# Mixture-of-experts lists that run on over both image sets: 39 tiles in place of 46

## The chip, the cores and the metric

One Trainium2 chip, one of its cores. The metric is device microseconds (us) of one execution of the whole program, given as the median of several runs.

## The reference, cut to what matters

Sixteen images of 256 tokens with 128 channels pass through a shifted-window attention layer, a full attention layer per image, and a mixture of experts. The change touches only the last:

```python
# t: 4096 tokens x 128
n = _ln_t(t)
logits = einsum(n, router_w) + router_b              # 8 experts
topk_val, topk_idx = top_k(logits, 2)
weights = softmax(topk_val)                          # 2 per token
h1, h2 = split(einsum(n, fc1_w) + fc1_b)             # per expert, 256 each
y = einsum(silu(h1) * h2, fc2_w) + fc2_b             # per expert, 128
t = t + sum over the two chosen experts of weight * y
```

The kernel computes only the two chosen experts per token: 2 x 4096 rows in all.

## The kernel before, in words

**Stages.** `pipeline` (L402) runs steps i = -2 to 21. In step i every engine works on several images at once, one per stage: stage X takes image i + 2, and the later stages G, A, M, Bm, T, R, L, K take images i + 1, i, i - 1 and so on down to i - 6. R makes the normalized tokens, L the router's logits, K the token's place in its expert's list. A step has eight slots n = 0 to 7, and each engine's program goes through them in order. In steps 18 to 21 the early stages have run out of images; step 18 still has the last of the attention, steps 19 to 21 have only R, L and K (21 only K).

**Lists.** For each image POOL writes its rows (token, weight, token number) to the DRAM tensor `slots` with four indirect DMAs (`scatter`, L643), at the places that K worked out. Each expert has a region there, cleared with zeros beforehand. There are two sets: images 0 to 11 (`SPLIT` = 12) and images 12 to 15. The second set's lists begin afresh, at an offset in the region (`ebase2`, and a memset of `ahead` at image 12).

**Tiles.** A tile is 256 rows of one expert. Set 0 has up to 31 tiles, set 1 up to 15; all 46 are always run, the last ones on empty rows. DVE finds each tile's expert and first row in `table(s, part)` (L1005), one part in each slot of the step in which the set's last image is at K (step 17 for set 0, step 21 for set 1), and which rows are real in `use_of_tiles` (L1058). A tile t then goes like this: SP gathers its rows (`gather`, L495; six buffers, so tile t waits for `yo` of tile t - 6); PE turns them (L1376), DVE copies them to `xs` (L1086), PE makes the two hidden halves (L1383), ACT the silu (L793), DVE the product `act` (L1094), PE the output (L1395), ACT adds a bias (L801), PE turns it back (L1405), DVE weights it to `yo` (L1113) and makes the row numbers `dst` (L1105, L1108), and POOL writes it to the DRAM tensor `ysl` with two indirect DMAs (`rows_depart`, L628). `yo` and `dst` have three buffers (`YB`): DVE makes `dst` of tile t only when the rows of tile t - 3 have landed (`rows_out`, L1099). ACT also copies each tile's weights (L784). The stages of neighbouring tiles overlap: DVE's `tile(t)` (L1116) copies tokens t + 1, makes `dst` of t - 2, `act` of t and `yo` of t - 2.

**Order.** The order is written out by hand on each engine. `BESIDE` (L57) puts tiles into slots: tiles 0 to 2 into step 18, eight into each of steps 19, 20 and 21; `IN_STEPS` = 27 tiles run there, and tiles 27 to 45 in a loop after the pipeline. In each slot an engine first does the stages' work and then the tile (PE does the hidden halves first). On POOL, `departures` (L606) puts the scatters of images 13 to 15 into slots 2 to 6 of steps 19 to 21, ahead of the slot's `rows_depart`.

**Joining.** Output group g is 512 tokens: its first and second choices are read back from `ysl` (`first_choices` on SP, L561; `second_choices` on ACT, L943), added to the residual (`join`, L1127) on DVE, with POOL adding the second choices of the even groups of set 1 (L765), and SP writes the result (L571). Groups 0 to 5 hold set 0's tokens. They are loaded while tiles 37 to 42 run (`JOIN_FIRST` = 36), joined in DVE's tiles 39 to 44, and written afterwards; groups 6 and 7 follow when all tiles' rows have landed.

Of the kernel before, what the change touches and what calls it, by code (L numbers as in the profile page):

```python
# [6 lines left out]
B, C = 16, 128  # L7
TOK = 256
# [15 lines left out]
TS = 256  # L24
NS = TS // 128
REGION = NTOK
NULL_ROW = E * REGION
# [8 lines left out]
SET_TILES = (most_tiles(SPLIT), most_tiles(B - SPLIT))  # L36
SET_FIRST = (0, SET_TILES[0])
NT = sum(SET_TILES)
# [3 lines left out]
XB = 6  # L42
# [105 lines left out]
def hybrid_kernel(nc, x_tok, x_ch, w0, wo0, bo0, pos, mask, ident_d, gmat_d, sel_d, iota_d,  # L148
# [5 lines left out]
    with ctx:  # L154
# [33 lines left out]
        upto = sb("upto", [128, E, E])  # L188
        tile_n = sb("tile_n", [128, SET_TILES[0]])
# [7 lines left out]
        ebase2 = sb("ebase2", [128, E])  # L197
# [47 lines left out]
        tiles_e = sb("tiles_e", [128, E])  # L245
        sums_e = sb("sums_e", [128, E, E])
        ends_e = sb("ends_e", [128, E])
        past = sb("past", [128, SET_TILES[0], E])
        pastn = sb("pastn", [128, SET_TILES[0], E])
        of_e = sb("of_e", [128, NT])  # L250
        begun = sb("begun", [128, NT])
        within = sb("within", [128, NT])
        first_row = sb("first_row", [128, NT])
        own = sb("own", [128, SET_TILES[0], E])
        ownn = sb("ownn", [128, SET_TILES[0], E])
        left = sb("left", [128, NT])
# [73 lines left out]
        def bank(name):  # L330
# [47 lines left out]
        y_in = [sem(f"y_in{n}") for n in range(1 + (B - SPLIT) * TOK // GRP)]  # L378
        o_dma = sem("o_dma")
        e_w, e_x, e_xT, e_h1, e_h2, e_sil, e_gat, e_y, y_ev, y_T, y_w, e_dst, o_one, o_even, o_odd = (  # L380
            sem(n) for n in ("e_w", "e_x", "e_xT", "e_h1", "e_h2", "e_sil", "e_gat", "e_y", "y_ev", "y_T", "y_w",
                             "e_dst", "o_one", "o_even", "o_odd"))
# [26 lines left out]
        def rows_landed(eng, s):  # L409


            for b in range(YB):
                eng.wait_ge(y_dma[b], 16 * NS * len(range(b, SET_FIRST[s] + SET_TILES[s], YB)))

        def lists_landed(eng, s):


            for p in range(RBUFS):
                eng.wait_ge(slot_dma[p], 4 * 16 * len(range(p, (SPLIT, B)[s], RBUFS)))

        SET_GROUPS = (range(0, SPLIT * TOK // GRP), range(SPLIT * TOK // GRP, NGRP))

        def loaded(g):


            return (0, 32 * len(SET_GROUPS[0])) if g in SET_GROUPS[0] else (g - len(SET_GROUPS[0]) + 1, 32)

        def joined(eng, g):


            if g in SET_GROUPS[0]:
                eng.wait_ge(o_odd, g + 1)
            elif g % 2:
                eng.wait_ge(o_odd, len(SET_GROUPS[0]) + sum(k % 2 for k in range(len(SET_GROUPS[0]), g + 1)))
            else:
                eng.wait_ge(o_even, sum(1 - k % 2 for k in range(len(SET_GROUPS[0]), g + 1)))

# [19 lines left out]
        def _(sp):  # L457
# [45 lines left out]
            def iteration(i, X, G, A, M, Bm, T, R, L, K):  # L503
# [15 lines left out]
                if L is not None and K is not None and K.j == SPLIT:  # L519
                    sp.wait_ge(t_drow, 1)  # L520
                    lists_landed(sp, 0)
                    for t in range(XB):
                        gather(t)
                for n in range(8):
# [36 lines left out]
            def first_choices(s):  # L561

                rows_landed(sp, s)
                for g in SET_GROUPS[s]:
                    sp.dma_start(yc[:, 0, g, :].rearrange("p (s c) -> p s c", c=C), ysl_v[0, g]).then_inc(y_in[loaded(g)[0]], 16)

            def results(s):

                for g in SET_GROUPS[s]:
                    joined(sp, g)  # L570
                    sp.dma_start(out_v[g], yc[:, 0, g, :].rearrange("p (s c) -> p s c", c=C)).then_inc(o_dma, 16)  # L571
# [15 lines left out]
        def _(pool):  # L587
# [40 lines left out]
            def rows_depart(t):  # L628

                pool.wait_ge(e_dst, 2 * t + 2)  # L630
# [18 lines left out]
            def iteration(i, X, G, A, M, Bm, T, R, L, K):  # L649
                if X is not None and X.j == GN_FIRST:  # L650
                    group_roots(1)
                if X is not None and X.j == 1:
# [8 lines left out]
                    pool.iota(ebase2[:, :], [[REGION, E]], base=SPLIT * TOK, channel_multiplier=0,  # L661
                              allow_small_or_imprecise_dtypes=True)
                    pool.iota(step_n[:, :], [[TS, MAXT]], base=0, channel_multiplier=0, allow_small_or_imprecise_dtypes=True)
                    pool.iota(tile_n[:, :], [[1, SET_TILES[0]]], base=0, channel_multiplier=0, allow_small_or_imprecise_dtypes=True)
# [3 lines left out]
                    pool.iota(upto[:, :, :], [[1, E], [-1, E]], base=0, channel_multiplier=0,  # L668
# [93 lines left out]
            for g in SET_GROUPS[1]:  # L762
                if g % 2 == 0:
                    pool.wait_ge(o_one, g + 1)
                    pool.tensor_tensor(yc[:, 0, g, :], yc[:, 0, g, :], yc[:, 1, g, :], ALU.add).then_inc(o_even, 1)  # L765
# [3 lines left out]
        def _(a):  # L769
# [8 lines left out]
            def weights(t):  # L778
# [3 lines left out]
                a.wait_ge(t_dexp, 1 if t < SET_FIRST[1] else 2)  # L782
# [956 lines left out]
```

## Time and profile before

| | us |
|---|---|
| median of 3 runs | 677.82 (669.8 to 683.59) |
| profiled execution, its own time | 677.32 |
| its span | 675.5 |
| PE busy | 583.9 (86%) |
| DVE busy | 455.4 (67%) |
| ACT busy | 422.8 (63%) |
| POOL busy | 406.4 (60%) |

How to read the rows further down. Times are us from the span's start. A timeline row has the start, the duration, the engine, the line, the operation with out<-in tiles and shapes, the count, and in brackets the idle time of the engine before it with what ended it. An engine named SPq or ACTq issues DMAs. A windows row has the stretch, its length, each engine's busy time with the count of instructions, PE's granted clock as a share of 2.4 GHz (0.50 is 1.2 GHz), the mean busy share of the 16 DMA engines, and GB/s. A chain row has the start and length of a piece of the chain that ended last. A DMA row ends with the median time from issue to landing.

### The profile page before, as it was taken

The numbers are of one execution on the slowest core, as the hardware profiler recorded it, in microseconds if no ns is written. First come the engines' busy times: TensorE is split into PE (matmuls) and PEld (weight loads), VectorE is DVE, ScalarE is ACT, GpSimd is POOL, SyncE is SP. The second block draws the span as 40 slices with busy tenths as digits, with TensorE's granted clock in tenths as the row PEclk, the third lists the DMA queues.
The fourth block names the chain that finished last, engine by engine and source line by source line (L and its number), as shares of the span: only waits on it lengthen the run. The fifth ranks groups of instructions, "written<-read, shape, count | busy, mean of one in ns | idle before, by whom it ended". The sixth has DMA issues, their size and how long they took to land.

```text
span 675.5 us, 18517 instructions
## 1 busy us (share of the span) xinstructions
PE 583.9 (86%) x6394; PEld 478.1 (71%) x6394; DVE 455.4 (67%) x1376; ACT 422.8 (63%) x943; POOL 406.4 (60%) x518
## 2 busy tenths in 40 slices
PE   3787889999989999999998898988989999899850
PEld 3566677777778777777777687766668788787640
DVE  3544677778777788787887867866636567665651
ACT  2454587787776877877777858544456566566430
POOL 5656755545555676676676755643526777765470
PEclk9787999999998999999999979999999999999895
DMA  7320322422413324224234132324623333335443
GB/s 203 95 88 1 87 71 83 126 43 87 125 28 112 64 91 129 56 102 130 51 104 112 52 116 55 103 60 105 198 57 87 88 92 96 88 96 186 143 142 97
DMA packets 56867, 64.96 MB, mean 96 GB/s; under 512 B 13315, under 2 KB 49923, under 8 KB 56259
## 3 DMA queue, kind: packets, MB, share of 16 engines
q1 hardware_dynamic: 50198, 50.52, 27.8%
q0 software_dynamic: 4992, 10.30, 4.5%
q10 hardware_dynamic: 1584, 2.95, 1.3%
q8 instruction: 53, 0.87, 0.6%
q14 instruction: 40, 0.32, 0.1%
HBM read 36.67 MB, written 29.56 MB: 98 GB/s over the span
## 4 chain that ended last, share of the span: by engine, by line
PE 43%; DVE 15%; issue 11%; POOL 10%; DMA 7%; ACT 7%; SPq 5%; ACTq 0%; DVEq 0%; POOLq 0%
PE pSA L1383 4%; PE pOA L1383 4%; PE pM L1395 4%; DMA q<-qst 3%; PE pTB L1504 3%; PE pOA L1545 3%; PE pG L1354 3%; PE pSA L1493 2%; POOL pa L717 2%; ACT ptb L883 2%; DVE mxb L1228 2%; PE pM L1563 2%; DVE mxa L1267 2%; DMA ysl<-yo,dst 2%; PE pOB L1522 2%
## 5 line engine op out<-in xcount | busy, mean ns | idle before, releaser
L633 POOL DMA_INDIRECT ysl<-yo,dst x92 | 90.6, 984 | 50.3 <-DVE yo L1113 27.3
L717 POOL TENSOR_TENSOR pa<-pa,mxa 128x512 f32<-128x512 f32 x64 | 66.7, 1042 | 83.2 <-DVE mxa L1267 83.0
L883 ACT ACTIVATE ptb<-pTB 128x512 f32<-128x512 f32 x128 | 76.6, 598 | 48.4 <-PE pTB L1504 48.3
L725 POOL TENSOR_TENSOR pa<-pa,rca 128x512 f32<-128x512 f32 x64 | 66.8, 1044 | 60.0 <-DVE rca L1287 58.3
L1277 DVE TENSOR_REDUCE sma<-pa 128x8 f32<-128x512 f32 x64 | 43.8, 684 | 54.5 <-ACT pa L879 54.5
L645 POOL DMA_INDIRECT slots<-rec,slot x64 | 64.6, 1009 | 15.5 <-issue 14.2
L911 ACT ACTIVATE pta<-pTA 128x512 f32<-128x512 f32 x64 | 38.9, 608 | 37.2 <-PE pTA L1586 36.3
L879 ACT ACTIVATE pa<-pa 128x512 f32<-128x512 f32 x64 | 40.5, 632 | 27.6 <-POOL pa L717 27.5
L1228 DVE TENSOR_REDUCE mxb<-pSB 128x2 fp32r<-128x512 f32 x64 | 43.7, 683 | 19.8 <-PE pSB L1469 19.0
L1504 PE MATMUL pTB<-q,kbd 100*128 100x256 f32 x256 | 55.6, 299 | 0.7 <-ACT ptb L883 0.7
L1383 PE MATMUL pOA<-xs,ws 128*128 128x256 f32 x184 | 48.2, 385 | 4.8 <-ACT sil L793 2.9
L842 ACT ACTIVATE v<-pG 64x256 f32<-64x256 f32 x120 | 45.3, 378 | 10.2 <-PE pG L1348 8.9
L1383 PE MATMUL pSA<-xs,ws 128*128 128x256 f32 x184 | 48.0, 383 | 4.2 <-DVE act L1094 4.2
L1228 DVE TENSOR_REDUCE mxb<-pSA 128x2 fp32r<-128x512 f32 x64 | 43.9, 685 | 11.1 <-PE pSA L1469 10.6
L1086 DVE COPY xs<-pG 128x256 f32<-128x256 f32 x46 | 19.5, 423 | 46.4 <-PE pG L1376 46.4
L801 ACT ACTIVATE yt<-pM,ws 128x256 f32<-128x256 f32 x46 | 21.8, 473 | 45.8 <-PE pM L1395 45.8
L1395 PE MATMUL pM<-act,ws 128*128 128x256 f32 x184 | 48.3, 386 | 0.5 <-DVE act L1094 0.5
L1545 PEld LDWEIGHTS pOA<-pta,v 128*64 128x64 f32 x1024 | 35.5, 139 | 18.4 <-issue 12.0
L1504 PEld LDWEIGHTS pTB<-q,kbd 100*128 100x128 f32 x256 | 43.1, 193 | 6.8 <-issue 1.8
L1586 PE MATMUL pTA<-ident,pa 128*128 128x128 f32 x256 | 41.3, 285 | 7.5 <-POOL pa L725 7.4
L1545 PE MATMUL pOA<-pta,v 128*64 128x64 f32 x1024 | 44.3, 229 | 1.9 <-ACT pta L911 1.5
L784 ACT ACTIVATE ws<-fw 128x773 f32 x46 | 38.9, 848 | 10.8 <-ACT yt L801 10.2
(224 smaller groups left out, 1742.6 us busy)
## 6 DMA issues: line engine op xcount, KB each, us to landing
slots<-sel_dram SPq DMA_DIRECT2D x16, 1040.0 KB
kbd<-kst SPq DMA_DIRECT2D x128, 48.0 KB, 2.2
q<-qst SPq DMA_DIRECT2D x64, 96.0 KB, 2.2
xt<-slots SPq DMA_DIRECT2D x46, 130.0 KB, 2.2
xch<-x_ch_dram SPq DMA_DIRECT2D x4, 512.0 KB, 7.1
xt<-x_tok_dram SPq DMA_DIRECT2D x16, 128.0 KB, 2.3
xch<-t SPq DMA_DIRECT2D x16, 128.0 KB, 6.1
fw<-f_dram SPq DMA_DIRECT2D x1, 2048.0 KB, 10.8
```

What stands on the lines that cost most here:

```text
L633: pool.indirect_dma_start(ysl, bass.IndirectOffsetOnAxis(ap=dst[:, t % YB, n:n + 1], axis=0), yo[:, t % YB, n, :], None).then_inc(y_dma[t ...
L645: pool.indirect_dma_start(slots, bass.IndirectOffsetOnAxis(ap=slot[:, J.j % RBUFS, k, s:s + 1], axis=0), rec[:, J.j % RBUFS, s, k, :], Non ...
L717: pool.tensor_tensor(pa[:, u, :, :], pa[:, u, :, :], mxa[:, u % 2, :].unsqueeze(2).to_broadcast([128, 8, WIN]), ALU.subtract).then_inc(sa_ ...
L725: pool.tensor_tensor(pa[:, u, :, :], pa[:, u, :, :], rca[:, b, :].unsqueeze(2).to_broadcast([128, 8, WIN]), ALU.mult).then_inc(sa_nrm, 1)
L842: last = a.activation(v0[WIN * half_:WIN * half_ + WIN, J.par, 2 * pr + w, :, :, half_, :], projection(J, value_use(pr))[WIN * w:WIN * w + ...
L883: a.activation(ptb[:, h % PTBUFS, :, :], pTB[:, :].rearrange("p (a b) -> p a b", a=2), ACT.Exp).then_inc(st_exp, 1)
L1228: v.tensor_reduce(mxb[:, Bm.par, n // QUAD, n % 2, r:r + 2], bank[:, :].rearrange("p (a k) -> p a k", a=2), AX.X, ALU.max, negate=True).th ...
L1277: v.tensor_reduce(sma[:, b, :], pa[:, u, :, :], AX.X, ALU.add).then_inc(sa_sum, 1)
L1383: mm = pe.matmul(bank[:, c * TS:(c + 1) * TS], ws[:, t % STG, w], xs[:, t % 2, :], start=True, stop=True)
L1395: mm = pe.matmul(pM[:, 0:TS], ws[:, t % STG, w], act[:, t % 2, c, :], start=(c == 0), stop=(c == 1))
L1504: mm = pe.matmul(pTB[:, kc * TOK:(kc + 1) * TOK], kbd1[J.par][0:MROW + QUAD, h // 2, h % 2, kc * 128:(kc + 1) * 128], q1[0:MROW + QUAD, J. ...
L1545: mm = pe.matmul(pOA[WIN * jj:WIN * jj + WIN, w * WIN:(w + 1) * WIN], v0[:, J.par, w, jj, u, :, :].rearrange("p a d -> p (a d)"), pta[:, u ...
```

## The change

The set's border goes out of the lists. An expert's list runs on from image 11 to image 12, so `ebase2` and the memset go. After image 11 the table (`whole_tiles`, eight parts in step 17) lists only tiles that are already full: at least 17 of them exist (`FULL`). The 22 others (`REST`) are placed by `other_tiles` in step 21 from the final counts: first the remaining tiles that hold any row of images 0 to 11, then the new ones, over 16 parts (8 experts, old and new) in place of 8. Together `NT` is 39. Full tiles need no validity masks, so their `dst` is one copy. `BESIDE` puts 3 tiles into step 18 and four into each of steps 19 to 21, in slots 0, 2, 4, 6. Tiles 15 and 16 follow the pipeline; then PE runs 12 products that keep it busy (`GATHER_AWAKE`), and tile 17's tokens are turned and copied at a place of their own. SP gathers tiles 17 to 38 only after the second table and all lists. Groups 0 to 5 are read back when 31 tiles' rows have landed, by SP behind its last gather and by ACT behind its last tile, and all eight groups are joined and written at the end.

The diff, cut to its core:

```diff
-SET_TILES = (most_tiles(SPLIT), most_tiles(B - SPLIT))
-SET_FIRST = (0, SET_TILES[0])
-NT = sum(SET_TILES)
+NT = most_tiles(B)
+FULL = -(-(TOPK * TOK * SPLIT - E * (TS - 1)) // TS)
+REST = NT - FULL
+OLD = most_tiles(SPLIT)
...
-IN_STEPS = 27
-JOIN_FIRST = 36
-JOIN_LAG = 3
-BESIDE = {18: (5, 6, 7), 19: range(8), 20: range(8), 21: range(8)}
+IN_STEPS = 15
+GATHER_AWAKE = 12
+BESIDE = {18: (5, 6, 7), 19: (0, 2, 4, 6), 20: (0, 2, 4, 6), 21: (0, 2, 4, 6)}
...                                                       # SP
                     for t in beside(i, n):
-                        if XB <= t + XB - 2 < SET_TILES[0]:
+                        if XB <= t + XB - 2 < FULL:
                             gather(t + XB - 2)
...
-            for t in range(IN_STEPS + XB - 2, NT):
-                if t == SET_FIRST[1]:
-                    sp.wait_ge(t_drow, 2)
-                    lists_landed(sp, 1)
+            sp.wait_ge(t_drow, 2)
+            lists_landed(sp, B)
+            for t in range(FULL, NT):
                 gather(t)
-                if t == JOIN_FIRST + XB - 2:
-                    first_choices(0)
-            results(0)
-            first_choices(1)
-            results(1)
+            rows_landed(sp, OLD)
+            first_choices(OLD_GROUPS)
+            rows_landed(sp, NT)
+            first_choices(NEW_GROUPS)
+            for g in range(NGRP):
+                sp.wait_ge((o_even, o_odd)[g % 2], g // 2 + 1)
+                sp.dma_start(out_v[g], ...)
...                                                       # POOL
-            for g in SET_GROUPS[1]:
-                if g % 2 == 0:
+            for g in range(0, NGRP, 2):
...                                                       # ACT
             for t in range(IN_STEPS, NT + 1):
                 tile(t)
-                if t == JOIN_FIRST:
-                    second_choices(0)
-            second_choices(1)
+            rows_landed(a, OLD)
+            second_choices(OLD_GROUPS)
+            rows_landed(a, NT)
+            second_choices(NEW_GROUPS)
...                                                       # DVE
+            def other_tiles(part):
+                wide = [128, REST, 2 * E]
...
+                if part == 3:
+                    v.tensor_tensor(past[:, :, :], tile_n ..., over_parts(ends), ALU.is_ge)
+                    v.tensor_tensor(shift[:, :, :], base[:, :, :], parts[:, :, :], ALU.add)
+                    v.tensor_reduce(of_part[:, :], past[:, :, :], AX.X, ALU.add)
+                    v.tensor_tensor(shift[:, :, :], shift[:, :, :], ends[:, :, :], ALU.subtract)
...
             def rows_out(t):
                 v.wait_ge(x_dma[t % XB], 16 * (t // XB + 1))
                 wait(v, y_dma[t % YB], 16 * NS * (t // YB))
-                wait(v, e_dst, 2 * t)
+                if t < FULL:
+                    v.tensor_copy(dst[:, t % YB, :], xt2[:, t % XB, :, C + 1].bitcast(u32))
+                    return
...
             for t in range(IN_STEPS, NT + 2):
                 tile(t)
-                if JOIN_FIRST + JOIN_LAG <= t < JOIN_FIRST + JOIN_LAG + len(SET_GROUPS[0]):
-                    join(t - JOIN_FIRST - JOIN_LAG)
-            for g in SET_GROUPS[1]:
+                if t == FULL - 1:
+                    tokens(FULL)
+            for g in range(NGRP):
                 join(g)
...                                                       # PE
+                if t == FULL - 1:
+                    for _ in range(GATHER_AWAKE):
+                        pe.matmul(pOB[:, 0:128], ones[:, :], ones[:, :], start=True, stop=True)
+                    turn_tokens(FULL)
```

`other_tiles` has 30 DVE operations in its eight parts: seven on 22 x 16 = 352 columns, two on 256, two on 128, the others on 44 or fewer.

## Rows read from the trace of the kernel before

**Rows 1.** Windows by stage: us, busy us (count) of each engine, clock, DMA share, GB/s.
```profile
506.10:531.80 25.70, 25.70 (x141) 21.88 (x140) 17.40 (x73) 17.00 (x36) 17.53 (x20) 1.00 0.32 89
531.80:558.80 27.00, 25.35 (x136) 21.46 (x136) 16.21 (x66) 16.97 (x34) 20.79 (x29) 1.00 0.32 90
...
649.40:675.50 26.10, 2.20 (x12) 1.30 (x9) 5.34 (x13) 0.95 (x2) 8.61 (x9) 0.62 0.30 91
```
**Rows 2.** DVE's timeline, one `act` per tile: tiles 3, 17, 28, 36, 45.
```profile
507.99 0.88 DVE L1094 SCALAR_TENSOR_TENSOR act<-pSA,ws,sil 128x256 f32<-128x256 f32 x2
...
554.32 0.88 DVE L1094 SCALAR_TENSOR_TENSOR act<-pSA,ws,sil 128x256 f32<-128x256 f32 x2
...
591.07 0.88 DVE L1094 SCALAR_TENSOR_TENSOR act<-pSA,ws,sil 128x256 f32<-128x256 f32 x2
...
615.32 0.88 DVE L1094 SCALAR_TENSOR_TENSOR act<-pSA,ws,sil 128x256 f32<-128x256 f32 x2
...
649.44 0.88 DVE L1094 SCALAR_TENSOR_TENSOR act<-pSA,ws,sil 128x256 f32<-128x256 f32 x2
```
**Rows 3.** DVE's timeline where steps 17 and 18 begin (`ahead`).
```profile
462.46 0.15 DVE L1161 TENSOR_TENSOR ahead<-ahead,both 128x8 bf16<-128x8 bf16 x1
...
482.11 0.06 DVE L1159 MEMSET ahead<- 128x4 uint32 x1
```
**Rows 4.** POOL's timeline: first two row writes, `rec` copies, last scatter.
```profile
506.93 0.95 POOL L633 DMA_INDIRECT ysl<-yo,dst  x1 [8.12 <-DVE yo L1113]
508.19 0.96 POOL L633 DMA_INDIRECT ysl<-yo,dst  x1 [0.30 <-issue]
...
533.18 0.75 POOL L744 COPY rec<-tn 128x256 f32<-128x256 f32 x2
...
582.86 0.96 POOL L645 DMA_INDIRECT slots<-rec,slot  x1 [0.30 <-issue]
```
**Rows 5.** DVE's timeline: table operations on 248, 120 and 31 columns.
```profile
482.38 0.41 DVE L1063 TENSOR_TENSOR own<-iota,of_e 128x248 f32<-128x248 f32 x1
...
483.72 0.19 DVE L1071 TENSOR_TENSOR left<-left,within 128x31 f32<-128x31 f32 x1
...
583.21 0.27 DVE L1063 TENSOR_TENSOR own<-iota,of_e 128x120 f32<-128x120 f32 x1
```
**Rows 6.** Chain that ended last: a gather behind six loads; the tail's landings.
```profile
622.91 8.70 DMA xt<-slots
...
657.93 2.24 DMA ysl<-yo,dst
...
660.57 5.24 DMA yc<-ysl
```
**Rows 7.** DMA issues: KB each, median us to landing.
```profile
xt<-slots SPq DMA_DIRECT2D x46, 130.0 KB, 2.2
...
slots<-rec,slot POOLq DMA_INDIRECT x64, 2.5
```
**Rows 8.** Windows, PE alone: us, PE busy (count), clock, DMA share, GB/s.
```profile
492.00:495.00 3.00, 1.33 (x6) 1.00 0.52 140
...
630.00:632.00 2.00, 0.35 (x2) 0.94 0.34 113
632.00:634.00 2.00, 2.00 (x8) 0.50 0.01 5
634.00:636.00 2.00, 2.00 (x9) 0.70 0.00 0
```
**Rows 9.** Timeline of all engines, joining the last two groups.
```profile
664.66 0.69 DVE L1132 TENSOR_TENSOR yc<-yc,xch 128x512 f32<-128x512 f32 x1 [10.15 <-DMA yc<-ysl]
665.43 1.25 POOL L765 TENSOR_TENSOR yc<-yc 128x512 f32<-128x512 f32 x1 [6.54 <-DVE yc L1132]
665.83 1.41 DVE L1132 TENSOR_TENSOR yc<-yc,xch 128x512 f32<-128x512 f32 x1 [0.48 <-DMA yc<-ysl]
```

More of the change, by code:

```diff
@@ L26 @@
 REGION = NTOK
-NULL_ROW = E * REGION
 SPLIT = 12
@@ L244, in hybrid_kernel @@
         over = sb("over", [128, E, MAXT])
[L245 to L256, printed above, removed]
+        below = sb("below", [128, E])
+        whole = sb("whole", [128, E, MAXT])
+        full_e = sb("full_e", [128, E])
+        old_e = sb("old_e", [128, E])
+        new_e = sb("new_e", [128, E])
+        sums = sb("sums", [128, 2 * E, 2 * E])
+        ends = sb("ends", [128, 2, E])
+        made = sb("made", [128, E])
+        base = sb("base", [128, 2, E])
+        parts = sb("parts", [128, 2, E])
+        shift = sb("shift", [128, 2, E])
+        rows_e = sb("rows_e", [128, 2, E])
+        past = sb("past", [128, REST, 2 * E])
+        pastn = sb("pastn", [128, REST, 2 * E])
+        of_part = sb("of_part", [128, REST])
+        second = sb("second", [128, REST])
+        beyond = sb("beyond", [128, REST])
+        begun = sb("begun", [128, REST])
+        within = sb("within", [128, REST])
+        first_row = sb("first_row", [128, REST])
+        own = sb("own", [128, REST, 2 * E])
+        ownn = sb("ownn", [128, REST, 2 * E])
+        left = sb("left", [128, REST])
         valid = sb("valid", [128, NT, NS])
@@ L407, in pipeline, with rows_landed, lists_landed @@
                     after(i)
-        def rows_landed(eng, s):
+        def rows_landed(eng, tiles):
             for b in range(YB):
-                eng.wait_ge(y_dma[b], 16 * NS * len(range(b, SET_FIRST[s] + SET_TILES[s], YB)))
-        def lists_landed(eng, s):
+                eng.wait_ge(y_dma[b], 16 * NS * len(range(b, tiles, YB)))
+        def lists_landed(eng, images):
             for p in range(RBUFS):
[L419 to L436, printed above, removed]
+                eng.wait_ge(slot_dma[p], 4 * 16 * len(range(p, images, RBUFS)))
+        OLD_GROUPS, NEW_GROUPS = range(0, SPLIT * TOK // GRP), range(SPLIT * TOK // GRP, NGRP)
         def slots_cleared(J):
@@ L1003, in _, with whole_tiles @@
             v.tensor_scalar(later[:, :], laterf[:, :], 0.0, None, ALU.is_gt).then_inc(z_order, 1)
-            def table(s, part):
-                k, tiles = 17 * s, slice(SET_FIRST[s], SET_FIRST[s] + SET_TILES[s])
-                some = slice(0, SET_TILES[s])
-                wide = [128, SET_TILES[s], E]
+            first, rest = slice(0, FULL), slice(FULL, NT)
+            some = slice(0, E)
+            def whole_tiles(part):
+                wide = [128, FULL, E]
                 if part == 0:
-                    last = (SPLIT, B)[s] - 1
-                    v.wait_ge(q_a1, last + 1)
-                    v.tensor_tensor(total[:, :], ahead[:, 1, :], both[:, last % 2, 1, :], ALU.add).then_inc(t_tot, 1)
-                    if s == 0:
-                        v.wait_ge(z_pool, 6)
-                        v.tensor_scalar(upto[:, :, :], upto[:, :, :], 0.0, None, ALU.is_ge).then_inc(z_order, 1)
+                    v.wait_ge(q_a1, SPLIT)
+                    v.tensor_tensor(total[:, :], ahead[:, 1, :], both[:, (SPLIT - 1) % 2, 1, :], ALU.add).then_inc(t_tot, 1)
+                    v.wait_ge(z_pool, 6)
+                    v.tensor_scalar(upto[:, :, :], upto[:, :, :], 0.0, None, ALU.is_ge).then_inc(z_order, 1)
@@ L1308, in iteration @@
                                         ALU.is_equal).then_inc(q_top, 1)
-                    if K is not None and K.j == SPLIT - 1 and n < 7:
-                        table(0, n)
+                    if K is not None and K.j == SPLIT - 1:
+                        whole_tiles(n)
                     if K is not None and K.j == SPLIT and n == 1:
-                        use_of_tiles(0)
+                        left_of_old()
                     if K is not None and K.j == SPLIT and n == 4:
@@ L1319, in iteration @@
                     if K is not None and K.j == B - 1 and n > 0:
-                        if n < 7:
-                            table(1, n)
-                        else:
-                            use_of_tiles(1)
+                        other_tiles(n)
             def after(i):
```

250 lines of the change are left out of this document (155 added, 95 removed).

## The prediction

> **What bounds the kernel now.** I read the windows by stage first, then DVE's and POOL's timelines of the tile stretch, then the chain. In steps 19 and 20 PE is busy 25.7 of 25.7 us and 25.4 of 27.0, DVE and ACT some 17 of 26 [rows 1]: the tiles set the pace and PE sets the tiles. From tile 28 to 36 eight tiles take 24.25 us, 3.03 us each, PE without a gap [rows 2]. Behind PE stands POOL: an indirect DMA is issued every 1.26 us [rows 4], a tile has two of them (2.52 us), and the scatters of images 13 to 15 go through the same queue. The tail, from the last `act` (649.44) to the end of the span (675.5), is 26.1 us [rows 2], in which PE works 2.2 us [rows 1].
>
> From tile 3 to tile 45 there are 42 steps of `act` in 141.45 us [rows 2]; at 3.03 they would take 127.3. So 14.2 us are stalls: 3.9 up to tile 17 (46.33 for 14 tiles), 3.4 up to tile 28 (36.75 for 11), none up to 36, and 6.85 from 36 to 45 (34.12 for 9). The last piece is the loads of the old groups: in the chain a gather lands 8.7 us after its issue there [rows 6], against a median of 2.2 [rows 7].
>
> **What the change removes.** Seven tiles, 46 to 39. The tile loops are fixed at `NT`, empty tiles run like full ones, so the seven are gone whatever the data: 7 x 3.03 = 21.2 us where PE sets the pace. That the change does not do what it says can be left out for this reason.
>
> **Up to tile 17 (a loss).** Nothing differs until step 19: the table for the first tiles ends one slot later, in slot 7 of step 17, some 0.5 us into the work that stands around 482 [rows 3], and what the first gathers wait for is the scatters of image 11, on POOL, not the table. `left_of_old` (5 small operations) replaces `use_of_tiles` (7). The new `upto` iota and the lost `ebase2` run in the prologue on POOL, beside the wait for input; at worst 0.5 us each way.
>
> Steps 19 to 21 now hold four tiles each, 12.1 us of PE, so PE no longer sets their length. I walked through the three queues in program order with the durations of before. POOL is what is left: from the first row write at 506.93 [rows 4] it has to issue 24 row writes (tiles 0 to 11) and 12 scatters (three images) before tile 11's rows are out, 36 x 1.26 = 45.4 us; two sets of `rec` copies (0.75 each [rows 4], and the token numbers), three `mine`, two `both` and a root, about 4 us; and some 2 us of waits for DVE's `yo`, as the first rows of step 19 are written almost as they come. That is 51 us: tile 11's rows are issued by 558.1 and land 2.24 later [rows 6], at 560.3. DVE's `dst` of tile 14 waits for that landing (three buffers), and behind it on DVE stand `act` of tile 16, `yo` of tile 14 and the copy of tile 17's tokens.
>
> The other path to tile 17 ends at about the same time. The 30 table operations cost, at 0.41 us for 248 columns and 0.27 for 120 [rows 5], some 0.52 for each of the seven on 352 columns, and about 0.2 for a small one (0.19 for 31 columns [rows 5]): 9 us against 5 for the old table, in slots where DVE's slack of 1.2 us per tile no longer hides all. The first rows come out of it near 554. The last four scatters stand before tile 11's rows on POOL, so they are issued by 555.6, land 2.5 later [rows 7], and the first gather, which SP holds behind both waits, lands 2.2 after that [rows 7], near 560.5. SP has nothing else in its queue there. PE's 12 products on 128 columns are worth six of 256, of which a tile has six in its 3.03 us, so under 2.6 us, and they run inside this wait. After it come two transposes, the copy, the hidden halves: `act` of tile 17 at about 565.3, where before it was 554.32 [rows 2]. Loss: 11.0 us. Bounds: below, PE alone (14 x 3.03 = 42.4 from 507.99, and 3 us for the break) gives 553.4, loss -0.9; above, steps as long as step 17, which has no tiles and the attention beside it, 482.11 - 462.46 = 19.65 us [rows 3], three of them 59 against the 50.5 walked, loss 19.5. I stay at 11.0, since POOL's sum is made of single durations.
>
> **Tile 17 to the last tile (the gain).** Before: 649.44 - 554.32 = 95.1 us for 28 tiles [rows 2]. After: 21 x 3.03 = 63.7, as no load stands before a gather on SP and POOL's 2.52 per tile is under 3.03. Gain 31.5: the seven tiles, 21.2, and the 10.25 us of stalls behind tile 17. SP's loads of the old first choices still fall into the last tiles, 1.5 MB where before there were 3; they can delay row writes, which have 6 us of slack by the three buffers. Bounds: 0, and the 6.85 measured before [rows 2]. I take 0.
>
> **The tail.** The old groups' joins lose their cover. Before, 10.7 us passed from the last `act` to the last landing (657.93 + 2.24 [rows 6]), with POOL late by the joins beside it; without them 9.5 (8 to 10.7). ACT issues its six old loads only after its last tile, about 2.5 us behind the last `act`; they run while the last rows go out, and the old joins, 9 DVE operations of 0.69 [rows 9], or 1.41 where POOL adds beside them [rows 9], run while the four new loads land (5.24 [rows 6]). The rest stays as it was, 15.3 us from the last landing to the end. What has no cover is six results of 256 KB that go out beside the new loads: between 0 and 5.24 (the new loads landing twice as late [rows 6]); I take 1.5, as the loads are issued first. The Trainium skill (DMA: Bandwidth & Descriptors, Issuing engines are not separate DMA queues) says that DMAs of the several issuing engines share the same 16 DMA engines and interleave, so SP and ACT add no rate; by that alone I would take the 5.24 and a sum higher by 3.7. The trace agrees as far as the gather of 8.7 us beside those loads goes. Tail: 9.5 + 15.3 + 1.5 = 26.3, against 26.1.
>
> **Sum.** 11.0 - 31.5 + 0.2 = -20.3; the span goes from 675.5 to 655.2. The profiled execution took 677.32, 0.5 under the median of 677.82, so the time to be measured is 677.82 - 20.3 = 657.5, say 658.
>
> **Rivals.**
> *The steps do not shrink.* K's chain over DVE, PE and POOL keeps its length, 19.65 us a step [rows 3]. For it speaks that the chain of eight slots is the same; against it that step 17 carries attention work on DVE and PE. 8.5 us more: 666.
>
> *The tail and the last tiles are not covered.* The loads cost what they did before (6.85) or the results push the new loads (5.24 in place of 1.5): 661 to 669, at the middle 664.
>
> *POOL does not bind.* Scatters and rows wait less than walked, and PE paces steps 19 to 21: up to 11.9 less; halfway 652.
>
> *Slower: PE's clock falls.* With four tiles in a step PE works about two thirds of the time. The granted clock held at 1.00 in a stretch where PE was busy 1.33 of 3 us, and went to 0.50, that is 1.2 GHz, in the stretch behind one in which PE was busy 0.35 of 2 us, with 0.70 in the next [rows 8]. In my walk PE idles for up to 2.3 us at a time, more like the first. A tile at 1.2 GHz costs PE up to 6.06 us, against 4.1 us per tile in the walk; held over the 14 tiles up to 17 that is 27 us, and the time 685. The point from which it turns slower is some ten of those tiles at the lower level; if it also stays for the 22 behind, it is far over 2% slower. The Trainium skill (TensorE: Matmul & The Clock Gate, HAM oscillation — how this bites in real kernels) describes a kernel whose matmul bursts are parted by DMA waits and that starts each burst at the low clock; by that rule this rival is the case, at 685. The trace shows one such fall, after the one long stall [rows 8].
>
> **How the numbers follow.** Forecast 0.60, steps 0.16, tail 0.11, POOL 0.07, clock 0.06. A measurement of this kernel tells about 2% from no change: under 664.3 is faster, over 691.4 slower. Under 664.3 fall 0.54 of the forecast, all of POOL's, half of the tail's and 0.04 of the steps': 0.70. Slower: half of the clock's, 0.03. The rest, 0.27, is the same. The range reaches from POOL's case to that of the steps with its runs' spread (669.8 to 683.59 before), 649 to 671; it leaves out the clock and the far ends.
>
> **What would show it.** 156 hidden matmuls per bank in place of 184; `act` of tile 17 near 565 and of tile 38 near 629; steps 19 to 21 of 14 to 20 us; POOL with hardly a gap from 523 to 558; PE's clock at 1.00 from 506 to 630; last rows landed near 638; eight joins in the last 20 us. I am wrong on the first term if POOL stands idle in steps 20 and 21, on the second if the tiles behind 17 are not 3.03 us apart, on the third if the last landing is more than 17 us from the end.

## The result and the profile after

The changed kernel takes 657.18 us (median; 653.04 to 659.75), the kernel before 678.34 beside it on the same chip: a ratio of 0.9726, with a 95% interval from 0.9668 to 0.9785. That ratio is 18.6 us of the 678.34. Some executions run slower, at a lower granted clock: ratios here are of fast executions alone, medians of all, and one profile, that of e10 below, is of a slow one, in which the clock is 1.00 from `act` 3 on. The profiled execution took 659.75 us, with a span of 657.6. The page of it begins so, and its matmul groups have the count that was named:

```profile
span 657.6 us, 18076 instructions
...
PE 568.5 (86%) x6306; PEld 465.9 (71%) x6306; DVE 444.0 (68%) x1323; ACT 409.2 (62%) x915; POOL 395.9 (60%) x506
...
L1444 PE MATMUL pOA<-xs,ws 128*128 128x256 f32 x156 | 41.1, 386 | 8.4 <-issue 4.0
```

PE is busy 15.4 us less than before (583.9), ACT and POOL 13.6 and 10.5 less. I read three stretches from DVE's `act` rows, as before [rows 2]: tiles 3, 17 and 38, the last. DVE's timeline of the changed kernel, with the two waits ahead of tile 17:

```profile
512.78 0.88 DVE L1160 SCALAR_TENSOR_TENSOR act<-pSA,ws,sil 128x256 f32<-128x256 f32 x2
...
563.13 0.17 DVE L1170 COPY dst<-xt 128x2 uint32<-128x2 uint32 x1 [4.08 <-DMA ysl<-yo,dst]
...
567.12 0.42 DVE L1152 COPY xs<-pG 128x256 f32<-128x256 f32 x1 [2.32 <-PE pG L1437]
...
567.53 0.87 DVE L1160 SCALAR_TENSOR_TENSOR act<-pSA,ws,sil 128x256 f32<-128x256 f32 x2
...
630.68 0.88 DVE L1160 SCALAR_TENSOR_TENSOR act<-pSA,ws,sil 128x256 f32<-128x256 f32 x2 [0.59 <-ACT sil L779]
```

| us | before | forecast | after |
|---|---|---|---|
| `act` 3 to 17 (the run-up) | 46.33 | 57.3 | 54.75 |
| `act` 17 to the last | 95.12 | 63.7 | 63.15 |
| last `act` to the end | 26.06 | 26.3 | 26.92 |
| `act` 3 to the end | 167.51 | 147.3 | 144.82 |

The three terms have the signs that were worked out: a loss of 8.4 (11.0 forecast), a gain of 32.0 (31.5), a tail longer by 0.9 (0.2). From `act` 3 on the changed kernel gains 22.7 us in these two profiles; by the ratio of whole times it is 18.6. The windows show what each stretch is made of; first steps 19, 20 and 21 and the tail (as [rows 1]), then the run-up and all tiles behind it:

```profile
510.70:524.25 13.55, 13.55 (x79) 11.87 (x78) 9.90 (x45) 9.24 (x20) 9.01 (x11) 1.00 0.30 84
524.25:539.65 15.40, 13.12 (x70) 10.70 (x69) 8.11 (x37) 8.41 (x17) 12.29 (x17) 1.00 0.32 83
539.65:557.30 17.65, 15.47 (x82) 12.71 (x80) 14.44 (x59) 10.83 (x21) 13.95 (x18) 1.00 0.25 72
630.70:657.60 26.90, 2.64 (x14) 1.70 (x12) 14.95 (x21) 0.95 (x2) 13.43 (x12) 0.64 0.62 195
...
512.78:567.53 54.75, 48.98 (x271) 41.17 (x270) 35.44 (x146) 29.94 (x59) 42.09 (x52) 1.00 0.32 88
...
568.00:632.00 64.00, 63.61 (x336) 54.78 (x334) 38.23 (x128) 42.73 (x84) 40.66 (x44) 1.00 0.36 107
```

Behind tile 17 PE works 63.61 of 64.00 us: no stall is left. In the run-up it works 48.98 of 54.75 us. The same window of before, between its `act` rows of tiles 3 and 17, reads:

```profile
507.99:554.32 46.33, 44.68 (x243) 38.09 (x242) 29.45 (x124) 29.20 (x59) 33.65 (x41) 1.00 0.31 90
```

So the loss of 8.4 is 4.3 us of more PE work and 4.1 us of more idling. The chain of waits says what the end of the run-up hangs on, and what the tail hangs on:

```profile
558.28 2.37 DMA slots<-rec,slot
...
561.52 2.21 DMA xt<-slots
...
563.78 0.44 PE pG L1437 x2
...
639.47 2.31 DMA ysl<-yo,dst
...
642.25 5.24 DMA yc<-ysl
...
647.51 1.30 DVE yc L1201 x2
...
648.84 1.64 DVE yc L1204
```

That is the last scatter, the gather behind it, the two transposes of tile 17; and in the tail the last rows, the new groups' loads (5.24, as in [rows 6]), the last join. POOL's timeline of the run-up: its first row write, the scatters of images 14 and 15, and the row write behind them:

```profile
511.57 0.96 POOL L622 DMA_INDIRECT ysl<-yo,dst  x1 [9.07 <-DVE yo L1182]
...
549.23 1.01 POOL L634 DMA_INDIRECT slots<-rec,slot  x1 [0.17 <-issue]
...
554.33 0.95 POOL L634 DMA_INDIRECT slots<-rec,slot  x1 [0.30 <-DVE yo L1182]
...
558.28 0.95 POOL L634 DMA_INDIRECT slots<-rec,slot  x1 [0.30 <-issue]
559.54 0.96 POOL L622 DMA_INDIRECT ysl<-yo,dst  x1 [0.30 <-issue]
```

From 521.75 to 571.86 it has no gap beyond the 0.3 us between issues.

### The profile page after: what moved, and what is told of

Read it like the earlier page. It is cut to its first block, busy times and chain, and to the rows that moved or that the text cites. A ratio compares the mean times of both kernels' runs of the same rounds, so it can differ in the third digit from the quotient of the medians.

```text
span 657.6 us, 18076 instructions
## 1 busy us (share of the span) xinstructions
PE 568.5 (86%) x6306; PEld 465.9 (71%) x6306; DVE 444.0 (68%) x1323; ACT 409.2 (62%) x915; POOL 395.9 (60%) x506
## 4 chain that ended last, share of the span: by engine, by line
PE 46%; DVE 14%; issue 11%; POOL 10%; ACT 7%; DMA 6%; SPq 4%; ACTq 0%; DVEq 0%; POOLq 0%
PE pOA L1444 4%; PE pSA L1444 3%; PE pM L1456 3%; PE pOA L1606 3%; DMA q<-qst 3%; PE pTB L1565 3%; PE pM L1624 3%; PE pSA L1554 3%; PE pG L1415 3%; ACT ptb L869 2%; PE pOB L1583 2%; DVE mxb L1292 2%; POOL ysl L622 2%; POOL pa L704 2%; PE pTA L1647 2%
## 5 line engine op out<-in xcount | busy, mean ns | idle before, releaser
L869 ACT ACTIVATE ptb<-pTB 128x512 f32<-128x512 f32 x128 | 76.5, 598 | 49.2 <-PE pTB L1565 49.1
L622 POOL DMA_INDIRECT ysl<-yo,dst x78 | 75.4, 967 | 43.3 <-DVE yo L1182 23.7
L634 POOL DMA_INDIRECT slots<-rec,slot x64 | 64.6, 1010 | 15.4 <-issue 14.2
L1292 DVE TENSOR_REDUCE mxb<-pSB 128x2 fp32r<-128x512 f32 x64 | 43.8, 684 | 20.3 <-PE pSB L1530 19.7
L1606 PEld LDWEIGHTS pOA<-pta,v 128*64 128x64 f32 x1024 | 36.0, 140 | 18.6 <-issue 12.4
L1444 PE MATMUL pOA<-xs,ws 128*128 128x256 f32 x156 | 41.1, 386 | 8.4 <-issue 4.0
L1152 DVE COPY xs<-pG 128x256 f32<-128x256 f32 x39 | 16.5, 423 | 43.9 <-PE pG L1437 42.7
L1407 PE MATMUL pG<-xnh,w0h 128*128 128x256 f32 x120 | 39.0, 325 | 5.5 <-ACT v L828 3.7
L1331 DVE TENSOR_REDUCE mxa<-pa 128x8 f32<-128x512 f32 x64 | 43.0, 672 | 0.0
L1444 PE MATMUL pSA<-xs,ws 128*128 128x256 f32 x156 | 41.2, 387 | 0.1
L1456 PE MATMUL pM<-act,ws 128*128 128x256 f32 x156 | 40.2, 380 | 0.4 <-ACT yt L787 0.4
```

The source lines that it names most:

```text
L622: pool.indirect_dma_start(ysl, bass.IndirectOffsetOnAxis(ap=dst[:, t % YB, n:n + 1], axis=0), yo[:, t % YB, n, :], None).then_inc(y_dma[t ...
L634: pool.indirect_dma_start(slots, bass.IndirectOffsetOnAxis(ap=slot[:, J.j % RBUFS, k, s:s + 1], axis=0), rec[:, J.j % RBUFS, s, k, :], Non ...
L869: a.activation(ptb[:, h % PTBUFS, :, :], pTB[:, :].rearrange("p (a b) -> p a b", a=2), ACT.Exp).then_inc(st_exp, 1)
L1292: v.tensor_reduce(mxb[:, Bm.par, n // QUAD, n % 2, r:r + 2], bank[:, :].rearrange("p (a k) -> p a k", a=2), AX.X, ALU.max, negate=True).th ...
L1444: mm = pe.matmul(bank[:, c * TS:(c + 1) * TS], ws[:, t % STG, w], xs[:, t % 2, :], start=True, stop=True)
L1456: mm = pe.matmul(pM[:, 0:TS], ws[:, t % STG, w], act[:, t % 2, c, :], start=(c == 0), stop=(c == 1))
```

## The experiments

My theory: the seven tiles are the gain; the run-up is set by POOL's queue; the old groups' joins cost the tail little. The rivals: the new order itself is faster or slower, DVE or PE sets the run-up, the 12 products or PE's clock matter, the stalls of before merely moved. All stretches below are read as in the table above; medians come from the timed runs, ratios are to the kernel before beside them. The ratio's interval parts only e1, e9 and e11 from the changed kernel's; e2a, e2b, e4, e5 and e8 have two to four runs each.

| run | median us | ratio [95%] | 3 to 17 | 17 to last | tail | 3 to end |
|---|---|---|---|---|---|---|
| e1, 46 tiles | 677.92 | 1.0042 [0.9996, 1.0088] | 55.02 | 85.23 | 27.50 | 167.75 |
| e2a, rows six tiles late | 655.48 | 0.9700 [0.9592, 0.9807] | 55.00 | 63.15 | 27.12 | 145.27 |
| e2b, six buffers alone | 652.50 | 0.9620 [0.9506, 0.9733] | 54.61 | 63.15 | 27.13 | 144.89 |
| e4, no products | 658.39 | 0.9707 [0.9583, 0.9830] | 56.67 | 63.17 | 26.65 | 146.49 |
| e5, no rows early in step 21 | 659.85 | 0.9770 [0.9672, 0.9868] | 53.75 | 63.16 | 27.14 | 144.05 |
| e7, K ahead of the rows | 652.80 | 0.9649 [0.9526, 0.9772] | 50.23 | 63.15 | 27.11 | 140.49 |
| e7 again | 652.82 | 0.9639 [0.9576, 0.9702] | 50.33 | 63.15 | 27.30 | 140.78 |
| after again, beside it | 659.74 | 0.9724 [0.9652, 0.9795] | 54.93 | 63.16 | 27.14 | 145.23 |
| e8, no old groups | 653.90 | 0.9671 [0.9553, 0.9788] | 54.92 | 63.15 | 25.99 | 144.06 |
| e9, before with late joins | 672.67 | 0.9964 [0.9917, 1.0011] | 46.25 | 89.12 | 30.25 | 165.62 |
| e10, row numbers ahead of the table | 654.24 | 0.9654 [0.9603, 0.9704] | 50.34 | 63.27 | 27.67 | 141.28 |
| e11, e10 without products | 649.91 | 0.9587 [0.9544, 0.9629] | 47.84 | 63.27 | 27.44 | 138.55 |

Each stretch repeats to some 0.2 us between profiles of one kernel (e7, after), their sum to 0.4; the time ahead of `act` 3 does not: in these profiles `act` 3 stands between 504.51 and 518.62. So small differences are read from the stretches.

**e1: seven empty tiles added to the changed kernel.**

```diff
-NT = most_tiles(B)
+NT = most_tiles(B) + 7
```

> The changed kernel with NT = 39 + 7, so that 29 tiles follow the second table and the last seven more run on empty rows; nothing else differs. Theory (the gain is the seven tiles that are gone, each 3.03 us, and the stalls of the old order are gone besides): the seven cost 7 x 3.03 = 21.2 us, the time goes from 657 to about 678, tile 17 stays where it is, and the run after the last act is as long as with 39. Rival (the gain comes from the order, not the count, since empty tiles hide behind other work): within 5 us of 657.

DVE's timeline of this run, tiles 17 and 45 (tile 3 at 506.85):

```profile
561.87 0.87 DVE L1160 SCALAR_TENSOR_TENSOR act<-pSA,ws,sil 128x256 f32<-128x256 f32 x2
...
647.10 0.88 DVE L1160 SCALAR_TENSOR_TENSOR act<-pSA,ws,sil 128x256 f32<-128x256 f32 x2
```

28 tiles take 85.23 us, 3.04 each. With 46 tiles the new order is worth nothing: `act` 3 to the end is 167.75 against 167.51. What the stalls of before gave back (95.12 - 85.23 = 9.9) the run-up and the tail took (8.7 and 1.4). The whole gain is the seven tiles: 22.1 us between tile 17 and the last (85.23 - 63.15), 3.15 for each tile, and 21.4 by the two ratios (1.0042 and 0.9726 of 677).

**e2a and e2b: six buffers for `yo` and `dst`; in e2a each tile's rows also leave six tiles later, not three** (the second part of the diff).

```diff
-YB = 3
+YB = 6
...
-                        if t >= 3:
-                            rows_depart(t - 3)
+                        if t >= 6:
+                            rows_depart(t - 6)
```

> Six buffers of yo and dst in place of three, and POOL writes the rows of tile t - 6 in the slot of tile t, in place of t - 3: three row writes of two issues, 7.6 us, leave POOL's queue ahead of the last scatters and go behind them. Theory (POOL's queue sets the stretch up to tile 17): the last scatter is issued earlier, until DVE's table (t_row ends near 555 in the changed kernel) or PE binds; act of tile 17 comes 2.5 to 6 us earlier against the start of step 19 (54.75 us from act 3 to act 17 in the changed kernel), the total 2 to 5 us under 657. Rival (the chain of K's slots over DVE and PE sets it, POOL only keeps up): act 17 within 1 us, total the same.

> Six buffers of yo and dst alone, the order on POOL unchanged. In the changed kernel DVE stands 4.08 us before dst of tile 14, for the rows of tile 11. Theory (two paths end together there, that wait and the gather behind the last scatters): the wait goes, tile 17 moves by less than 1.5 us, since its gather still comes from the scatters on POOL. Rival (the wait for the buffer is the path): act 17 about 3 us earlier.

e2b went as I held: with more buffers `act` 16 comes 47.15 us after `act` 3 in place of 50.48, and tile 17 no sooner, since the gather is what it waits for. e2a did not: six row writes fewer ahead of the last scatter, and this still went out 45.6 us after `act` 3 (550.62), where the changed kernel has 45.5. Its POOL timeline shows where the saving went:

```profile
508.24 0.72 POOL L681 TENSOR_TENSOR rs<-rs,half 128x2 f32<-128x2 f32 x1 [12.30 <-DVE rs L1358]
...
513.99 1.06 POOL L634 DMA_INDIRECT slots<-rec,slot  x1 [4.79 <-DVE slot L1252]
...
550.62 0.96 POOL L634 DMA_INDIRECT slots<-rec,slot  x1 [0.30 <-issue]
```

The rows gone from step 19 left POOL idle there, waiting for K's work on the other engines; from 514 on it was as full as before. A sum of POOL's issues counts what it must do, not when the work arrives.

**e5: no rows in step 21 until slot 6** (six buffers; tiles 8 to 11 leave there, behind the scatters).

```diff
-                        if t >= 3:
+                        if i == 21:
+                            if n == 6:
+                                for k in range(t - 6, t - 2):
+                                    rows_depart(k)
+                        elif t >= 3:
```

> Six buffers of yo and dst, and in step 21 POOL writes no rows until the last scatters are out, then those of tiles 8 to 11 together. The run with all rows three tiles later took load from POOL only in step 19, where POOL stood idle for K (12.3 and 4.8 us), and not from the stretch in which it has no gap; this one does, 7.6 us. Theory (from slot 5 of step 19 on POOL's queue sets K and with it the last scatters): act 3 to act 17 goes from 54.75 to 51 to 52.5 us, where t_row of DVE's table is the next bound; the total 2 to 4 us under the changed kernel. Rival (DVE's table and slots set it): within 1 us of 54.75.

Only 1.0 us, of 2.3 to 3.8 expected. Its POOL timeline, at image 15's first scatter:

```profile
551.30 0.97 POOL L634 DMA_INDIRECT slots<-rec,slot  x1 [4.11 <-DVE slot L1256]
```

The scatters now stood ready to issue and their row numbers were late: DVE makes them in slot 5, behind the table's parts and the tiles, and from POOL's own `mine`, which may stand behind step 20's rows. e7 tries that.

**e7: K ahead of the rows in step 20 too** (e5, and POOL's `rec` copies with their waits one slot earlier, and step 20's rows only in slots 4 and 6).

```diff
-                    if n == 7 and L is not None:
+                    if n == (6 if i > 18 else 7) and L is not None:
...
+                        elif i == 20:
+                            if n in (4, 6):
+                                for k in ((4, 5), (6, 7))[n // 6]:
+                                    rows_depart(k)
```

> As the run without rows in step 21, and besides: in steps 19 and 20 the rec copies go one slot earlier, ahead of the scatters and rows of slot 6, and in step 20 POOL writes no rows before slot 4 (then two tiles' rows there and two in slot 6). In the changed kernel DVE stood 3.02 us for rec and 2.06 us for mine in step 20, and 0.92 and 0.52 in step 21. Theory (K's chain on POOL behind row writes): most of these 6.5 us go as well, act 3 to act 17 in 47 to 49.5 us, the total 5 to 7 us under the changed kernel, about 651. Rival (PE and DVE pace the tiles there): within 1 us of the run without rows in step 21.

> The run that put K ahead of the rows, again on the same chip as the two others: act 3 to 17 about 50.2 us by the profile, the time 4 to 5 us under the changed kernel's if POOL's order of K and rows is worth what the first run showed; by the rival, that the gap there was between chips, within 1 us of it.

> The changed kernel itself beside the two others: act 3 to 17 about 54.75 us, act 17 to 38 63.15, last act to the end 26.9; time about 20 us under the kernel before.

The run-up falls by 4.5 us to 50.23, short of the 47 to 49.5 expected, and by 4.6 when both kernels ran on one chip (50.33 against 54.93). The ratios there differ by 0.0085, some 5.8 us, but their intervals overlap. Of the 4.5 us e5 had 1.0; the other 3.5 come from two moves made together, the copies one slot earlier and the rows of step 20 later, and no run parts them. The windows of steps 19 and 20 of the first e7 run:

```profile
506.25:519.79 13.54, 13.54 (x79) 11.87 (x78) 9.87 (x46) 9.25 (x20) 9.05 (x12) 1.00 0.29 84
519.79:532.16 12.37, 12.37 (x70) 10.78 (x69) 8.59 (x36) 8.18 (x17) 10.01 (x17) 1.00 0.33 92
```

Step 20 is 12.37 us in place of 15.40, and PE is busy in all of it. Two waits remain in the same run, on POOL and on DVE:

```profile
544.11 0.96 POOL L634 DMA_INDIRECT slots<-rec,slot  x1 [1.79 <-DVE slot L1260]
...
554.05 0.17 DVE L1178 COPY dst<-xt 128x2 uint32<-128x2 uint32 x1 [3.57 <-DMA ysl<-yo,dst]
```

**e10 and e11: the row numbers ahead of the table** (e7 with a seventh buffer, tile 7's rows also behind the scatters); **e11 also without the 12 products** (the last two lines). The moved copy is `slot` from `slotf`.

```diff
-                    if K is not None and n == 5:
+                    if K is not None and n == (4 if K.j == B - 1 else 5):
...
-GATHER_AWAKE = 12
+GATHER_AWAKE = 0
```

> On top of the run that put K ahead of the rows: a seventh buffer, tile 7's rows also behind the last scatter, and in step 21 DVE's copy of the row numbers (slot) in slot 4, ahead of the table's parts 4 and later. If DVE's order of table and row numbers is what is left of the run-up (the 1.79 us wait for slot, the 3.57 us wait for tile 8's rows): last scatter issued some 37 us after act of tile 3 (39.6 there), act 3 to 17 about 48 us (50.2 there), the rest unchanged at 63.15 and 27.1, time about 2 us under that run. Rival (the 12 products, the table's end or the landing of the rows bind there already): act 3 to 17 stays within 0.7 us of 50.2 and the time within 1 us of that run.

> The run with the row numbers ahead of the table, without the 12 products. There the last scatter went out 37.4 us after act of tile 3 as meant, but act 17 came no sooner (50.34): PE's two transposes of tile 17 stand right behind the products (562.71 for 2.84 us, then 565.39), and the gather, issued by SP at 559.3, should have landed near 562.3. If the products had become the bound: transposes right behind tile 16's work, act 3 to 17 about 47.8 us, PE's clock stays at 1.00 as it idles under 1 us, the time some 2.5 us under that run. Rival (the gather lands later than I read, behind the row writes): PE waits for it in their place, act 3 to 17 stays at 49.5 to 50.5.

In e10 the last scatter went out 37.4 us after `act` 3 (e7: 39.6), as meant, and DVE's wait for rows was gone (POOL still stood 2.31 us for `slot`, at 552.23), but `act` 17 came no sooner. PE's timeline at that place shows why (tile 16's last work, the products, tile 17's transposes):

```profile
562.49 0.38 PE L1474 MATMUL pTB<-ident,yt 128*128 128x128 f32 x2
562.71 2.84 PE L1731 MATMUL pOB<-ones 128*128 128x128 f32 x24
565.39 0.38 PE L1445 MATMUL pG<-ident,xt 128*128 128x128 f32 x2
```

The transposes stand behind the products with no gap: the tokens lay there and the filler was the wait. In e11 PE goes from the one to the other:

```profile
554.09 0.38 PE L1474 MATMUL pTB<-ident,yt 128*128 128x128 f32 x2
554.30 0.38 PE L1445 MATMUL pG<-ident,xt 128*128 128x128 f32 x2
```

The run-up was expected at 47.8 and is 47.84. This version beats both kernels: 649.91 us, a ratio of 0.9587 whose interval lies clear of the changed kernel's, and 6.3 to 6.7 us under it from `act` 3 on. Its run-up's window has PE busy for 45.20 of 47.84 us; 1.51 of the rest is one wait of PE for ACT's copy of tile 16's weights, at 551.42.

**e4: the changed kernel without the products.**

> The 12 products before tile 17's transposes left out (their result is never read). Theory: they lie inside the wait for the gather (2.84 us from 560.8, the gather lands at 563.7), so the path does not get shorter; PE is idle for about 3 us more, and if its clock falls as it did after the long stall before, the tiles behind run at 0.50 for a few us and tile 20 comes 1 to 3 us later. Rival (the products stand on the path): act 17 up to 2.8 us earlier.

PE's timeline of this run at the break, then its clock in windows there:

```profile
562.34 0.44 PE L1437 MATMUL pG<-ident,xt 128*128 128x128 f32 x2 [2.71 <-DMA xt<-slots]
563.78 1.71 PE L1444 MATMUL pOA<-xs,ws 128*128 128x256 f32 x4 [1.01 <-issue]
```

```profile
561.00:563.00 2.00, 0.44 (x2) 0.20 (x2) 0.99 (x4) 0.11 (x1) 1.62 (x2) 1.00 0.68 163
563.00:565.00 2.00, 1.22 (x4) 1.05 (x5) 0.68 (x3) 0.00 (x0) 1.46 (x2) 0.78 0.60 164
565.00:567.00 2.00, 2.00 (x7) 1.45 (x6) 0.00 (x0) 0.84 (x2) 1.42 (x2) 0.50 0.37 99
567.00:569.00 2.00, 2.00 (x11) 1.80 (x10) 1.33 (x5) 0.45 (x1) 0.96 (x1) 0.86 0.20 66
```

Without the filler PE idles 2.71 us for the gather, the next products run at 0.50 (four in 1.71 us, where they take 1.10 in the changed kernel, at 564.90), and the run-up is 1.9 us longer (1.7 against the second profile). So the products save some 1.9 us where the gather is late (e4 against after) and cost 2.5 where it is not (e10 against e11).

**e8: the old groups neither read, nor joined, nor written.**

```diff
-            rows_landed(sp, OLD)
-            first_choices(OLD_GROUPS)
...
-            for g in range(NGRP):
+            for g in NEW_GROUPS:
```

> Leaves out the reading back, the joining and the writing of output groups 0 to 5 (twelve loads, six of eight joins, six results); only groups 6 and 7 are written. Theory (the old groups lie beside the last rows and the new loads and cost the tail 0 to 1.5 us): from the last act to the end 25.4 to 26.9 us, against 26.9 in the changed kernel. Rival (the uncovered loads and results hold the tail): 19 to 23 us.

The tail falls from 26.92 to 25.99: 0.9 us (1.2 against the second profile, 27.14) for all of the old groups' 3 MB of loads, six joins and 1.5 MB of results.

**e9: the kernel before, with the old groups' loads behind its last gather and all joins at the end.**

```diff
-                if t == JOIN_FIRST + XB - 2:
-                    first_choices(0)
-            results(0)
+            first_choices(0)
             first_choices(1)
+            results(0)
...
```

ACT's loads and DVE's joins are moved likewise.

> The kernel before with only the order of its tail changed to that of the changed kernel: groups 0 to 5 read back by SP behind its last gather and by ACT behind its last tile, joined and written at the end; 46 tiles, two sets of lists. Theory (the 6.85 us of stalls behind tile 36 come from the six loads ahead of SP's gathers and go with them): act 36 to act 45 in 27.3 us in place of 34.1, the tail up to 1.5 us longer, total about 671 against 677. Rival (the stalls only move into the tail): total within 2 us of 677.

Tiles 17 to 45 lose 6.0 us of stalls (95.12 to 89.12), the tail grows by 4.2 (26.06 to 30.25), where at most 1.5 was expected: 1.9 us in all, a ratio whose interval reaches 1. The chain of the tail, with the old joins:

```profile
645.83 5.27 DMA yc<-ysl
...
651.19 0.70 DVE yc L1130
...
651.92 0.69 DVE yc L1133
...
660.49 1.64 DVE yc L1133
```

Here both adds of the six old joins are DVE's, 12 of 0.69 us, and they begin 11.0 us after the last `act`: in this kernel all old groups share one semaphore (`loaded`), so the first join waits for all twelve old loads, the last of them the one at 645.83. The new loads have landed when DVE comes to them. In the changed kernel each pair of groups has a semaphore of its own, the joins begin after 6.4 us (637.04), and POOL does every other group's second add. Moving joins out of the tiles pays little without a tail that hides them.

## Why the prediction held, and where a step missed

**What the change removes** held: 21 steps of `act` at 3.007 us against the 3.03 taken, 156 hidden matmuls per bank, and e1 shows that the seven tiles are the gain.

**Up to tile 17** had the sign and most of the size (11.0 forecast, 8.4 measured); the term was mis-sized in two places and its account of the bound fell short. POOL's sum of 51 us counts 36 whole issues; from the first row write to the start of tile 11's last one (511.57 to 560.80, one issue behind the row at 559.54) it measured 49.2, or 50.5 with that issue's 1.26. The sum itself held, then, but 1.26 us was counted twice: the landing times that I added behind it begin where an issue begins. In the kernel before the issue whose landing takes 2.24 in [rows 6] starts at the same 657.93:

```profile
657.93 0.96 POOL L633 DMA_INDIRECT ysl<-yo,dst  x1 [0.30 <-issue]
```

The first gather landed 50.95 us after `act` 3, not 52.5: 1.55 us, most of it this double count, as without it the same terms give 51.0. From there to `act` 17 I had 4.8 us and it took 3.80: 1.0 us. Together the 2.55 by which the run-up is shorter than forecast.

The step that failed is "12.1 us of PE, so PE no longer sets their length". The four tiles are not all of PE's work there, as R, L and K have products too: step 19 is 13.55 us in which PE is busy throughout (14 to 20 were named), and step 20 is 12.37 of PE alone once POOL's order lets it (e7). e2a and e5 show that POOL's queue is not a plain sum: taking row writes out gave 0 and 1.0 us. By the sign that I named, POOL idle in steps 20 and 21, the term would have stood: a full queue did not show that its length is the bound. What e7 to e11 take out of the changed kernel's 54.75 are 4.5 us by putting K's work ahead of row writes on POOL, and then, with the row numbers ahead of DVE's table, 2.4 by leaving out the products. The 47.84 that is left is 1.5 over before and 2.4 over my lower bound of 45.4. Not run: e7 without the products alone; so how the 2.4 share between the DVE order and the products is open, but e10 shows that the order alone gives nothing.

The table's price held: 0.53 us for 352 columns, where 0.52 was worked out from [rows 5]. Its end came sooner: `t_row` at 555.06 is 42.3 us behind `act` 3, where the 554 of the forecast is 46.0 behind. DVE's timeline:

```profile
547.42 0.53 DVE L1092 TENSOR_TENSOR past<-tile_n,ends 128x352 f32<-128x352 f32 x1
...
555.06 0.20 DVE L1126 TENSOR_SCALAR t_row<-first_row 128x22 int32<-128x22 f32 x1
```

"12 products ... run inside this wait" held for the changed kernel (e4) and no longer where the wait is shorter (e10). By their row they took 2.84 us in e10, as in the changed kernel (560.82), not under 2.6.

**Tile 17 to the last** held: 63.15 against 63.7, and the 0 taken for the old loads beside the last tiles; of the bounds 0 and 6.85 the lower one.

**The tail** held in its sum (26.92 against 26.3), with other parts: the last landing stands 11.1 us after the last `act` (641.78), where 9.5 was taken and 10.7 was the upper bound, so POOL's rows did not go out sooner without the joins beside them. When the last `act` runs, POOL is only at the rows of tile 35; from there to tile 38 it makes eight issues without a gap, to 639.47, and the last needs 2.31 to land. The first of them:

```profile
630.35 0.96 POOL L622 DMA_INDIRECT ysl<-yo,dst  x1 [0.81 <-DVE dst L1177]
```

From the last landing to the end it is 15.8 (16.8 forecast). So the near hit of this term is two errors, 1.6 and -1.0, that all but cancel. The Trainium skill (DMA: Bandwidth & Descriptors, Issuing engines are not separate DMA queues) says that DMAs of all issuing engines interleave on the same 16 DMA engines; by that I would have added 3.7 us. In this case the trace does not bear the price out: the new loads took 5.24 us with the results issued beside them, as before without them, and e8 puts all of the old groups at 0.9.

**The rivals.** PE's clock did not fall: 1.00 in every window above up to 632. In e4 it fell, from 563 to 569, for a loss of 1.9 us. The Trainium skill's rule (TensorE: Matmul & The Clock Gate, HAM oscillation — how this bites in real kernels), matmul bursts that start at the low clock behind a DMA wait, agrees with the one burst behind e4's wait of 2.71 us, where the clock fell in the next windows; in the changed kernel, with the products in that wait, it did not fall. Steps of K's old length did not come either (13.5, 15.4 and 17.65 us against 19.65). "POOL does not bind" was a chance of 0.07 at 652; this kernel is not that case, but other orders reach 650 to 654 (e7, e10, e11).

**Nothing differs until step 19** missed by a little: step 17 is 20.54 us in both profiles of the changed kernel, against 19.65 before [rows 3] and 19.63 in e9, which has the old table. So some 0.9 us, put at nothing, goes with the table's part in slot 7. Step 18 gives about half of it back in the second profile, not in the first. The rest of what stands ahead of `act` 3 (512.78 against 507.99) did not come again: in the second profile `act` 3 stands at 504.87.

**The number** was met more closely than its terms, 657.18 against 658, and that is partly luck. From `act` 3 on the kernel gained 22.7 us where 20.3 was forecast; the whole time gained 18.6 by its ratio, and 18.7 (0.9724) where it ran beside e7. The 4 us between lie ahead of `act` 3, where profiles of one kernel differ by more than that, and 22.7 is at the edge of the ratio's interval (14.6 to 22.5 us); whether a part beyond step 17 is the change's stays open.

## What to carry to other kernels

Cost a fixed loop by its passes: seven passes fewer of a loop that PE fills were worth about what PE takes for them, and the reordering around it nothing. Where a queue is always busy, don't take its sum for the bound: ask which of its entries another engine waits for and put those ahead (e7 moved the same issues and gained 4.5 us; e2a delayed the same rows and gained none). Filler that keeps an engine awake has to be taken out again once the wait that it fills is gone (1.9 us saved, 2.5 us lost).

## What the runs showed of the hardware that I had not expected

Adds on DVE and POOL stretch each other far more than [rows 9] let me think. DVE's and POOL's timelines of the changed kernel's tail:

```profile
638.37 0.69 DVE L1204 TENSOR_TENSOR yc<-yc 128x512 f32<-128x512 f32 x1
...
640.30 3.26 DVE L1204 TENSOR_TENSOR yc<-yc 128x512 f32<-128x512 f32 x1
```

```profile
640.51 2.49 POOL L751 TENSOR_TENSOR yc<-yc 128x512 f32<-128x512 f32 x2
...
648.29 1.64 POOL L751 TENSOR_TENSOR yc<-yc 128x512 f32<-128x512 f32 x1 [2.40 <-DVE yc L1201]
```

The same add takes DVE 0.69 us alone, 3.26 beside two of POOL's, and 1.64 at the very end (648.84 in the chain), where it is on the path. Each time DVE's add ends 0.55 or 0.56 us behind POOL's: 643.56 behind 643.00, 650.48 behind 649.93, and 667.24 behind 666.68 in [rows 9]. The Trainium skill (SBUF — State Buffer, Who interferes with whom) says that a DVE instruction with two SBUF inputs contends with a GpSimd one that reads SBUF, and calls the port pair that they share an exclusive lock. The trace agrees as far as DVE goes: 0.55 of its 0.69 us comes after POOL is done, also where its row begins 0.21 ahead of POOL's (640.30). POOL's add took 1.25 in [rows 9], begun behind DVE's add before it (665.35), and 1.64 at the end, begun at 648.29 while DVE's adds of 647.51 still ran. That POOL waited for those fits the lock too, but no run here tests it.
